# Cross-attention on eight cores: one weight cast moved ahead, two value copies on another engine, two transposes copied in halves

**Profiler page.** One profiled execution on the slowest core, in us unless ns is written; L12 is line 12 of the kernel. 1 busy time (PEld: TensorE's weight loads), 2 busy tenths in 40 slices (PEclk: granted clock), 3 DMA queues, 4 the chain that ended last, 5 costly groups with the idle time before them and its releaser, 6 DMA issues.

```text
span 103.5 us, 2396 instructions; the slowest of 8 cores (102.3 to 103.5 us)
## 1 busy us (share of the span) xinstructions
PE 96.4 (93%) x996; PEld 85.2 (82%) x996; DVE 59.9 (58%) x98; ACT 58.9 (57%) x114; POOL 18.6 (18%) x28
## 2 busy tenths in 40 slices
PE   4989999975999999999999999999999999999980
PEld 4968999944988898799879997999798899988860
DVE  0145763339861992798059905990697199168711
ACT  4165954457507685595459545944596762557410
POOL 2000200083000017005400480053004700200000
PEclk9999999999999999999999999999999999999999
DMA  2589999910000000000000000000000000000001
GB/s 64 148 240 286 285 323 340 344 54 0 0 0 6 0 0 3 6 3 0 0 6 0 0 0 6 0 0 0 0 6 0 0 0 6 0 0 0 6 0 51
DMA packets 2602, 5.65 MB, mean 55 GB/s; under 512 B 288, under 2 KB 1056, under 8 KB 2464
## 3 DMA queue, kind: packets, MB, share of 16 engines
q1 hardware_dynamic: 2592, 5.51, 17.2%
HBM read 5.37 MB, written 0.13 MB: 53 GB/s over the span
## 4 chain that ended last, share of the span: by engine, by line
PE 88%; DMA 4%; ACT 2%; POOL 2%; issue 1%; DVE 0%; SPq 0%
PE ps L466 46%; PE ps L575 15%; PE ps L548 10%; PE ps L561 9%; DMA c_raw<-ctx 4%; PE ps L480 3%; PE ps L504 3%; POOL wk_hl L258 2%; ACT wk_hl L326 1%; ACT v L307 1%; DVE osb L452 0%; ACT c_hl L314 0%; SPq L207 0%; ACT ctx_hl L363 0%; PE ps L496 0%
## 5 line engine op out<-in xcount | busy, mean ns | idle before, releaser
L433 DVE TENSOR_REDUCE minus_max<-ps 128x1 f32<-128x1024 f32 x16 | 18.9, 1220 | 22.7 <-PE ps L548 22.7
L466 PE MATMUL ps<-c_hl,wk_hl 128*128 128x512 f32 (+1 forms) x120 | 25.4, 358 | 2.2 <-POOL wk_hl L258 1.8
L466 PEld LDWEIGHTS ps<-c_hl,wk_hl 128*128 128x128 f32 x120 | 19.3, 189 | 7.8 <-issue 4.8
L466 PE MATMUL ps<-wv_hl,c_hl 128*128 128x256 f32 x192 | 25.3, 285 | 0.0
L466 PEld LDWEIGHTS ps<-wv_hl,c_hl 128*128 128x128 f32 x192 | 24.1, 191 | 0.9 <-issue 0.4
L302 ACT ACTIVATE probs<-ps,minus_max 128x1024 f32<-128x1024 f32 x16 | 17.9, 1118 | 9.7 <-DVE minus_max L433 9.7
L307 ACT COPY probs_T<-ps 128x512 f32<-128x512 f32 x30 | 15.5, 601 | 5.6 <-PE ps L561 5.6
L575 PE MATMUL ps<-probs_T,v 128*64 128x128 f32 x256 | 16.1, 276 | 0.1
L575 PEld LDWEIGHTS ps<-probs_T,v 128*64 128x64 f32 x256 | 14.0, 137 | 1.4 <-ACT probs_T L307 0.3
L548 PE MATMUL ps<-k_hl,q_hl 64*128 64x512 f32 x96 | 13.3, 405 | 0.0
L368 DVE TENSOR_TENSOR k_hl<-ps,k_hl 128x512 fp32r<-128x512 f32 (+1 forms) x20 | 11.1, 578 | 2.9 <-ACT k_hl L290 2.9
(11 more groups left out here) (41 smaller groups left out, 55.5 us busy)
## 6 DMA issues: line engine op xcount, KB each, us to landing
wv_raw<-wv SPq DMA_DIRECT2D x4, 256.0 KB, 8.8
wq_raw<-wq SPq DMA_DIRECT2D x2, 512.0 KB, 9.0
wo_raw<-wo SPq DMA_DIRECT2D x1, 1024.0 KB, 13.4
c_raw<-ctx SPq DMA_DIRECT2D x3, 256.0 KB, 6.2
wk_raw<-wk SPq DMA_DIRECT2D x2, 384.0 KB, 9.8
wk_raw<-wk SPq DMA_DIRECT2D x2, 128.0 KB, 3.3
c_raw<-ctx SPq DMA_DIRECT2D x2, 128.0 KB, 4.2
x_and_nw<-x SPq DMA_DIRECT2D x1, 129.0 KB, 5.9
```

Of the source, the lines that this page charges most:

```text
L433: nc.vector.tensor_reduce(minus_max[:, h:h + 1], S[h % 2].rearrange("p b k -> p (b k)"), AX.X, ALU.max, negate=True).then_inc(max_done, 1)
L466: last = mm(dst, lhs(l, c), rhs(r, c), start=(m == 0), stop=(m == len(terms) - 1))
```

**Old kernel.**

| what | value |
|---|---|
| median of 3 runs | 107.34 us (105.44 to 108.32) |
| the profiled execution, its own time | 105.27 us |
| span of its slowest core (all cores) | 103.5 us (102.3 to 103.5) |
| TensorE matmul busy (PE) | 96.4 us, 93% |
| VectorE busy (DVE) | 59.9 us, 58% |
| ScalarE busy (ACT) | 58.9 us, 57% |
| GpSimd busy (POOL) | 18.6 us, 18% |
| share of TensorE in the chain that ended last | 88% |

**Task.**

```python
var = jnp.mean(jnp.square(x), axis=-1, keepdims=True)
normed = x * jax.lax.rsqrt(var + EPS) * norm_w           # x: (2, 512, 256)
q = split_heads(normed @ wq)                             # wq, wk, wv: (256, 1024)
k = split_heads(ctx @ wk)                                # ctx: (2, 1024, 256)
v = split_heads(ctx @ wv)
scores = jnp.einsum('bhqd,bhkd->bhqk', q, k)
attn = jax.nn.softmax(scores, axis=-1)
out = x + merge_heads(jnp.einsum('bhqk,bhkd->bhqd', attn, v)) @ wo   # wo: (1024, 256)
```

**Modification.** The list entry `("wk", 2)` moves from behind the first scores' last value unit to a place ahead of the first queries unit, on ScalarE (the cast) and on GpSimd (the remainder) alike. The value units V(1, 0) and V(1, 2), which VectorE copied out of PSUM, are copied out by ScalarE. For the last head, number 15, each of the two banks of transposes is copied out in two halves, by ScalarE for one bank and by VectorE for the other; TensorE waits for the first halves ahead of that head's first product with the values, and for the second halves ahead of the fifth.

```diff
-                ("K", 1, 3), ("Q", 0), ("wv", 1), *V(0, 6), ("wk", 2),
+                ("K", 1, 3), ("wk", 2), ("Q", 0), ("wv", 1), *V(0, 6),
                 *scores(0), *K(2), *V(1, 0, 2),
...
+        LATE_VALUES = (1, 4)
+        LAST_PARTS = [slice(0, KT // 2), slice(KT // 2, KT)]
...
         # ScalarE
-                elif what == "V" and i[0] == 0:
+                elif what == "V" and tuple(i) < LATE_VALUES:
...
+                    if h == NH - 1:
+                        act.wait_ge(*ready(n))
+                        for part in LAST_PARTS:
+                            nc.scalar.copy(probs_T[:, j, part, rows(half)], bank(n).rearrange("p (k q) -> p k q", q=DK)[:, part]
+                                           ).then_inc(aux_free[BANKS[n]], 1)
+                        continue
...
         # VectorE
-                if what == "V" and i[0] > 0:
+                if what == "V" and tuple(i) >= LATE_VALUES:
...
-                    nc.vector.tensor_copy(probs_T[:, h % 2, :, rows(half)],
-                                          bank(n).rearrange("p (k q) -> p k q", q=DK)).then_inc(aux_free[BANKS[n]], 1)
+                    for part in (LAST_PARTS if h == NH - 1 else [slice(0, KT)]):
+                        nc.vector.tensor_copy(probs_T[:, h % 2, part, rows(half)], bank(n).rearrange("p (k q) -> p k q", q=DK)[:, part]
+                                              ).then_inc(aux_free[BANKS[n]], 1)
...
         # TensorE, PV
-                            if k == 0:
+                            if 2 * t + j == NH - 1 and k in (part.start for part in LAST_PARTS):
+                                for half in range(KH):
+                                    pe.wait_ge(aux_free[BANKS[number("T", NH - 1, half)]], 1 + k // (KT // 2))
+                            elif k == 0:
```

**After the run.** New time over old: 0.9838, so faster.

| what | before | after |
|---|---|---|
| median of 20 runs | 105.38 us (104.65 to 108.32) | 104.28 us (103.01 to 106.69) |
| ratio after / before | | 0.9838, 95% interval 0.9802 to 0.9874 |
| ratio, second comparison | | 0.9802, 95% interval 0.9749 to 0.9855 |
| spans of the cores in the profiled execution | 102.3 to 103.5 us | 100.1 to 104.9 us |

The kernel became faster, by 1.6% in the first comparison and by 2.0% in a second one. The medians, and the profiled execution of after, include executions in which some cores were granted a lower TensorE clock, and the ratios leave these out; so after is read here on core 7, whose granted clock was 1.000 in both traces.

What follows compares the result with a forecast made beforehand. TensorE, busy for 93% of the span, bounds the kernel, so its gaps count: 1.76 + 0.1 + 0.25 = 2.1 us off. From 107.34 this gives 105.2, from 105.27 it gives 103.2; expected 104.6 us, between 103.0 and 106.0.

Steps and rivals of the forecast that it cites:

- The predicted time, 104.6 us: Whole kernel: 105.2 us from the median 107.34, 103.2 from the profiled 105.27; expected 104.6, between 103.0 and 106.0.
- The sum, 2.1 us: Whole kernel: total saving from the K(2) gap, value copies and halves, 1.76 + 0.1 + 0.25 us.
- The gap ahead of K(2) goes whole, 1.76 us: Ahead of the K(2) products: with the cast moved, GpSimd's remainder ends near 20.9, before first scores end; saves 1.76 us.
- The value copies on ScalarE add perhaps 0.1 us: At the second head's transposes, held up by VectorE's value copy: an idle ScalarE copying instead gains perhaps 0.1 us.
- The last transposes in halves, 0.25 us: At the end, last products' weight loads wait 0.30 us for copies; with halves TensorE starts some 0.25 us earlier.
- The strongest way to be slower: Weights landing only at about 22 us: cast holds queries' copy and first scores; about 108.5 us, chance of slower 0.03.
- The stretches behind the second scores move along: Later stages: all are chained by TensorE and move along with it; no size of their own given.

Runs made afterwards that it cites:

- second comparison: The full change run again, unaltered, against the kernel before: ratio 0.9802 (0.9749 to 0.9855).

**Why the prediction was right in its main cause and wrong in its number.**

The main cause of the measured outcome: TensorE no longer idles 1.76 us ahead of the K(2) products, the keys of the third pair of heads. That wait ended with GpSimd's remainder of the second large group of key weights, which followed a cast that ScalarE made late; with the cast moved into ScalarE's wait for the queries, the stretch from the first scores to K(2) fell from 3.41 to 1.59 us on all cores. With the move alone the kernel took 0.9878 of the time before (0.9807 to 0.9949); with the two other parts (two value copies on ScalarE, the last transposes copied in halves) and the cast in its old place 0.9984 (0.9918 to 1.0049).

- **The predicted time, 104.6 us: this step failed, by its starting point.** The prediction had a saving of 2.1 us and two times to take it from: the median of three runs, 107.34, and the profiled execution's 105.27. It took a point between the results that they gave, because two of three times were high; 104.6 + 2.1 puts the kernel before at 106.7 us. Over 20 runs its median is 105.38: the profiled execution was the typical one. Against that, 104.6 says a gain of 0.7%, and the kernel gained 1.6% in one comparison and 2.0% in the next. That the median after, 104.28, lies near 104.6 and inside the stated range is luck: 0.9838 of 105.38 is 103.7, and the sum taken from 105.27 gave 103.2.
- **The sum, 2.1 us: it came out, its terms did not.** From the first scores to the last output product a core takes 79.03 us before and 76.89 after (median of eight), 2.1 us less. This is 2.0% of 105.4, which the second comparison gave (0.9802); the first gave 0.9838, with an interval that begins at 0.9802. The two intervals overlap, so no cause of its own is needed for the difference. What scatters is the part ahead of the queries' product, which the change doesn't touch: there the cores took 11.0 to 12.2 us in the trace of before, 11.2 to 15.8 in the first trace of after, and 11.1 to 11.9 when the same kernel ran again.
- **The gap ahead of K(2) goes whole, 1.76 us: the gap went, but not all of it arrived.** With the cast moved alone only 1.33 us came off: this term was too large by 0.43. The prediction moved everything behind the gap along with TensorE. But VectorE starts its remainders of K(2) 6.2 us after the first scores in the kernels before and after alike, behind the normalising of the first probabilities. So TensorE reaches the transposes earlier and waits for VectorE twice: about 0.20 us for the remainders of K(2), and, with the value copies still on VectorE, 0.48 us for the second of these, where it waited 0.19 before.
- **The value copies on ScalarE add perhaps 0.1 us: mis-sized.** In the kernel before, where TensorE was late, its wait for them was 0.19 us. Without the moved cast the two copies are worth 0.10 us, as was said; behind it they are worth 0.56 (from the first scores to the last output product 77.70 us with the cast moved alone, 77.14 with these copies on ScalarE too), because they take off a wait that the first part of the change makes longer. That the sum came out is luck, two errors that cancel: 1.33 + 0.56 + 0.25 measured, 1.76 + 0.1 + 0.25 forecast.
- **The last transposes in halves, 0.25 us: right.** With the last transposes copied whole the end takes 2.81 us, with halves 2.54, and nothing else moves. A half takes 0.42 us on VectorE, where 0.4 was assumed.
- **The strongest way to be slower, weights that land only at 22 us and hold up the first scores: didn't happen.** On core 7 the cast starts at 17.00 right behind the copy of the keys ahead of it, and the queries' copy that follows it still waits 0.68 us for TensorE. From the queries' product to the first scores every core takes 3.35 to 3.36 us in both kernels.
- **The stretches behind the second scores move along: right.** From the second scores to the last products with the values it takes 65.64 us in the kernel before, and 65.62 to 65.65 in all five traces of changed ones.

**What to carry to other kernels.**

When a wait of the bounding engine is taken away, read again every wait behind it with that engine earlier by the amount: a wait of 0.2 us on an engine that stays where it was can become half a microsecond, and moving that engine's work is then worth more than the old trace shows. A cast that other engines wait for belongs into the idle time of its engine ahead of an operation that waits anyway, if its data are there by then; the idle time in that operation's row (here 1.42 us for a cast of 0.84) says whether it fits. A forecast in microseconds needs one starting point: with few runs that scatter, take the execution whose rows the sum was made from, and not a value between two.

**What the runs showed of the hardware that was not expected.**

On core 2 of the first trace of the kernel after, TensorE waited 2.50 us between the first two key products, for the cast of the second tile's weights, and the granted clock fell. TensorE's timeline there, and the same core by stretches (us, busy time and instructions of PE, PEld, DVE, ACT and POOL, then the granted clock, DMA share and GB/s):

```profile
5.54 1.11 PE L478 MATMUL ps<-c_hl,wk_hl 128*128 128x256 f32 x6 [0.23 <-ACT c_hl L319]
9.15 1.68 PE L478 MATMUL ps<-c_hl,wk_hl 128*128 128x256 f32 x6 [2.50 <-ACT wk_hl L331]
10.63 2.76 PE L478 MATMUL ps<-wv_hl,c_hl 128*128 128x256 f32 x12
...
18.42 1.67 PE L478 MATMUL ps<-wv_hl,c_hl 128*128 128x256 f32 x12
```

```profile
5.00:9.00 4.00, 1.42 (x9) 0.95 (x8) 0.77 (x2) 1.05 (x3) 0.00 (x0) 0.89 0.80 256
9.00:15.00 6.00, 5.85 (x27) 5.85 (x28) 3.34 (x7) 3.68 (x10) 0.75 (x2) 0.50 1.02 313
15.00:20.00 5.00, 5.00 (x44) 5.00 (x44) 2.91 (x7) 2.30 (x6) 0.00 (x0) 1.00 1.00 336
```

From 9 to 15 us the clock was 0.50 of full, its lower level of 1.2 GHz, and twelve products with the values took 2.76 us instead of 1.67. So on core 2 that wait near the start was followed by slower matmuls, on top of its own length. The length of a wait alone doesn't decide it. Two other cores of the same trace waited about as long, core 6 (first line) and core 3 (second line):

```profile
9.85 2.90 PE L478 MATMUL ps<-wv_hl,c_hl 128*128 128x256 f32 x12 [2.10 <-ACT wv_hl L334]
9.68 1.86 PE L478 MATMUL ps<-wv_hl,c_hl 128*128 128x256 f32 x12 [2.16 <-ACT wv_hl L334]
```

From 9 to 12 us the granted clock was 0.64 on core 6 and 1.00 on core 3, behind the longer of the two waits. What made the difference stays open. The wait of 1.76 us that the change removes did not lower the clock: on all cores of the kernel before the mean granted clock was 0.999 or above, and on core 7 the K(2) products took 2.99 us behind the wait and 3.02 without it. That wait cost its length, and no slower matmuls behind it.
